# Self-attention with inverse sums from ScalarE, gates scaled on ScalarE, a reordered opening, and seven rebuilt weight parts

**Trace summary.** The page is one execution under the profiler, slowest core; times in us unless marked ns, Lnnn a source line. Parts: engine busy times, 40 slices in busy tenths (PEclk is TensorE's granted clock), DMA queues, the critical chain, the costliest instruction groups (busy, mean ns, idle before and its releaser), DMA issues. The chain is left out here.

```text
span 418.6 us, 5904 instructions; the slowest of 8 cores (409.8 to 418.6 us)
## 1 busy us (share of the span) xinstructions
PE 354.5 (85%) x1720; PEld 218.1 (52%) x1720; DVE 332.7 (79%) x491; ACT 140.0 (33%) x219; POOL 29.4 (7%) x51
## 2 busy tenths in 40 slices
PE   0897889759989999999998785058999999999995
PEld 0442338647766586658764652034333334377774
DVE  2187966997997999899987889669979999997322
ACT  0211111001113110311032130239968999883220
POOL 1002000000201020102013020200000010010000
PEclk9998998968989999999999699585599999999999
DMA  6758699671162022005024038569100000000001
GB/s 195 253 162 281 226 287 330 149 264 74 35 236 101 2 101 70 0 2 170 2 76 108 35 54 97 120 208 239 50 2 25 4 25 28 2 26 2 0 2 50
DMA packets 14834, 42.83 MB, mean 102 GB/s; under 512 B 5016, under 2 KB 5728, under 8 KB 12116
## 3 DMA queue, kind: packets, MB, share of 16 engines
q1 hardware_dynamic: 14228, 41.90, 33.7%
q10 hardware_dynamic: 576, 0.56, 0.5%
HBM read 35.31 MB, written 2.91 MB: 91 GB/s over the span
## 5 line engine op out<-in xcount | busy, mean ns | idle before, releaser
L986 PE MATMUL a_pj<-a_xT,ae_chunks 128*128 128x256 f32 x256 | 61.6, 399 | 1.7 <-DMA ae_chunks<-in_wqk 1.7
L986 PEld LDWEIGHTS a_pj<-a_xT,ae_chunks 128*128 128x128 f32 x256 | 50.3, 201 | 9.4 <-issue 2.1
L1913 DVE TENSOR_REDUCE x_mx<-x_pairs 128x2 f32<-128x1024 f32 x32 | 37.8, 1215 | 4.0 <-PE x_pairs L2060 4.0
L2103 PE MATMUL x_ps<-x_planes,q_identb 128*128 128x512 bf16 (+1 forms) x144 | 39.7, 373 | 0.2
L940 PE MATMUL a_pj<-ae_chunks,a_xT 128*128 128x512 f32 x64 | 32.5, 664 | 6.9 <-DMA ae_chunks<-in_wg 5.0
L1671 ACT ACTIVATE x_E<-x_pairs 128x1024 f32<-128x1024 f32 x32 | 32.3, 1031 | 7.2 <-PE x_pairs L2081 7.1
L940 PE MATMUL a_pj<-ae_wv,a_xT 128*128 128x512 f32 x64 | 29.2, 602 | 0.4 <-DVE a_rm L660 0.4
L2103 PEld LDWEIGHTS x_ps<-x_planes,q_identb 128*128 128x128 bf16 x144 | 13.2, 98 | 26.4 <-issue 20.1
L940 PEld LDWEIGHTS a_pj<-ae_chunks,a_xT 128*128 128x128 f32 x64 | 13.1, 212 | 24.6 <-issue 24.6
L660 DVE TENSOR_TENSOR a_rm<-a_pj,a_rope 128x1024 f32<-128x1024 f32 x16 | 19.5, 1217 | 6.2 <-PE a_pj L986 6.2
L2060 PE MATMUL x_pairs<-c_K,x_Q 53*128 53x512 f32 x64 | 19.0, 605 | 3.9 <-DMA x_Q<-xo_q_low 2.7
(11 more groups left out here) (209 smaller groups left out, 654.0 us busy)
## 6 DMA issues: line engine op xcount, KB each, us to landing
ae_chunks<-in_wqk SPq DMA_DIRECT2D x8, 1024.0 KB, 10.0
ae_chunks<-in_wg SPq DMA_DIRECT2D x4, 1024.0 KB, 9.6
ae_wv<-in_wv SPq DMA_DIRECT2D x4, 1024.0 KB, 8.7
a_wo<-in_wo SPq DMA_DIRECT2D x4, 1024.0 KB, 6.5
a_lev<-in_w SPq DMA_DIRECT2D x3, 704.0 KB, 6.6
a_aw<-in_w SPq DMA_DIRECT2D x3, 704.0 KB, 6.7
a_wt<-in_w SPq DMA_DIRECT2D x6, 352.0 KB, 3.0
weights_scratch<-a_wt SPq DMA_DIRECT2D x6, 352.0 KB, 3.9
```

The costliest lines, as they stand in the source:

```text
L986: last = mm(pj[:, j % 2, b * T:(b + 1) * T], w[:, c, j * P:(j + 1) * P], xT[:, c, :], start=c == 0, stop=c == C - 1)
L1913: V.reduce_max(mx[:, u % 2, at:at + 9:8], place_of("score", u, p), AX_X).then_inc(pm_done, 1)
L2103: step = mm(ps[:, 0, 0:c1 - c0], identb[:], plane(i, j)[:, c0:c1], start=j == 0, stop=j == STEPS - 1)
```

**Starting point.**

| | before |
|---|---|
| median of 4 runs | 419.0 us (417.9 to 420.15) |
| profiled execution | 420.14 us, span of its slowest core 418.6 us |
| spans of the cores | 409.8 to 418.6 us |
| mean granted clock of TensorE, core by core | 0.916 to 0.925 |
| TensorE matmul busy | 354.5 us, 85% |
| VectorE busy | 332.7 us, 79% |
| ScalarE busy | 140.0 us, 33% |
| GpSimd busy | 29.4 us, 7% |
| DMA | 42.83 MB, mean 102 GB/s |
| VectorE idle in the opening, waiting for raw weights (`a_lev`, `a_aw`) | 10.7 and 2.6 us |
| TensorE idle in the opening, waiting for gate weights | 5.0 us |
| TensorE idle ahead of cross-attention's first matmul | 14.2 us |
| one rebuilt part on VectorE, sum of its 25 steps | 18.5 us (the groups of its steps, over six parts) |

**Reference program.**

```python
x = x + attn(layernorm(x))        # 16 heads, DK = 128, M = 64 slots, T = 256
x = x + xattn(layernorm(x), ctx)  # 16 heads of 16
x = x + ffn(layernorm(x))         # w1, w2, w3 after nf4_roundtrip

# attn, after q, k (rope), v, and s = clip(hs @ Ws1.T @ Ws2.T + bs2, -32, 32)
es  = exp(s)
enz = exp(-cumlogsumexp(s))       # one over the running sum of es
A   = where(mask, q k^T * scale, 0)
ok  = enz * (A @ es)
qv  = softmax(ok)
W2  = where(mask, (qv * enz) @ es^T, 0)
o   = W2 @ v
o_n = o * rsqrt(mean(o * o) + EPS) * g_norm_weight
out = (o_n * silu(hs @ Wg.T)) @ Wo.T

# nf4_roundtrip: blocks of 64 are scaled by their largest value, each
# value goes to the nearest of 16 levels, times its requantised scale
```

**Modification.** The inverse of the running sums is no longer one reciprocal on VectorE: ScalarE takes the logarithm and the exponential of its negative, and VectorE corrects that by one Newton step of two products. The gates are first multiplied by the inverse root on ScalarE, in place, in eight instructions, and VectorE multiplies half a unit's output by them in one instruction. Loads of the opening are issued in another order, two rotated projections of unit 1 (`project_qk(1, 0)` and `project_qk(1, 1)`) and one rotation move into unit 0, and seven parts are rebuilt in self-attention instead of six, with the rebuilding steps spread anew. The two raw weight buffers of the opening use the rotation tile `rm` in place of the level tile. ScalarE's function tables are loaded by explicit instructions.

```diff
     return V.tensor_tensor(by_block(w), by_block(neg), of_part(nf4.deq, k), ALU.mult)
 
 
-ATT_PARTS = 6
+ATT_PARTS = 7
 CHUNK_SLOTS = 4
 
 
...
         qf, qi, smax = sb("qf", [SBP, 3, 2], BF16), sb("qi", [SBP, 3, 2]), sb("smax", [SBP, 3, 2])
 
 
-        half_raw = [nf4.lev[:].rearrange("p l n -> p (l n)"), aw[:].rearrange("p i c -> p (i c)")[:, 0:NFLAT // 4].bitcast(BF16)]
+        half_raw = [rm[:].rearrange("p a b t -> p (a b t)")[:, 0:NFLAT // 4].bitcast(BF16), aw[:].rearrange("p i c -> p (i c)")[:, 0:NFLAT // 4].bitcast(BF16)]
 
         def scale_tile(rows, dt, at=0):
             cols = rows[0:SBP, at:at + (384 if dt == F32 else 192)]
...
             load_raw(0)
             load_raw(1)
             load_chunk(1)
-            sp.dma_start(mask[:], a["causal"]).then_inc(late_in, 16)
+            load_part(0)
+            load_chunk(2)
             load_raw(2)
             load_raw(3)
-            load_chunk(2)
+            load_chunk(3)
+            sp.dma_start(mask[:], a["causal"]).then_inc(late_in, 16)
             sp.dma_start(m4[:], a["mask4"]).then_inc(m_in, 16)
             sp.dma_start(gn[:], a["gnorm"]).then_inc(late_in, 16)
             sp.dma_start(identb[:], a["identb"]).then_inc(late_in, 16)
             load_raw(4)
             load_raw(5)
-            load_chunk(3)
-            load_part(0)
+            load_v(0)
             load_part(1)
-            load_v(0)
+            load_chunk(4)
+            load_chunk(5)
 
             sp.wait_ge(scaler_done, SCALERS)
             sp.dma_start(scaler_dram.rearrange("i (p b) -> p i b", p=P), largest[:].rearrange("p (i b) -> p i b", i=3)).then_inc(flat_out, 16)
             sp.wait_ge(flat_out, 16)
             sp.dma_start(listed, scaler_dram.rearrange("i (p a b) -> p i a b", p=SBP, a=2)).then_inc(flat_in, 16)
-            load_chunk(4)
-            load_chunk(5)
+            load_chunk(6)
+            load_chunk(7)
             load_v(1)
-            load_chunk(6)
-            load_o(0)
-            load_chunk(7)
             sp.wait_ge(scale_step, SCALE_STEPS)
             sp.dma_start(deq_dram.rearrange("i (p a b) -> p i a b", p=SBP, a=2), rebuilt).then_inc(deq_out, 16)
             sp.wait_ge(deq_out, 16)
             sp.dma_start(nf4.deq[:].rearrange("p (i b) -> p i b", i=3), deq_dram.rearrange("i (p b) -> p i b", p=P)).then_inc(deq_in, 16)
+            load_o(0)
             load_o(1)
             sp.wait_ge(rows_step, 13)
             sp.dma_start(rows_dram.rearrange("r (p t) -> p r t", p=P), mrows[:].bitcast(F32)).then_inc(rows_out, 16)
...
                 act.wait_ge(qvT_ready, m + 1)
                 nc.scalar.activation(turned[:], pok[:, 0, :], ACT.Copy).then_inc(qvT_done, 1)
 
+            def inverse_guess(n):
+
+                act.wait_ge(cum_ready, n + 1)
+                after(act, prob_enz, n - 1)
+                nc.scalar.activation(enz[:, n % 2], ps[:, 0, :].rearrange("p (t m) -> p t m", t=4), ACT.Ln).then_inc(logs_done, 1)
+                act.wait_ge(logs_done, n + 1)
+                nc.scalar.activation(enz[:, n % 2], enz[:, n % 2], ACT.Exp, scale=-1.0).then_inc(guessed, 1)
+
+            def scaled_gates(m):
+                act.wait_ge(ors_done, m + 1)
+                for b in range(2):
+                    for i in range(4):
+                        t, head = i // 2, 4 * m + 2 * b + i % 2
+                        view = gs[:, t, head * P:(head + 1) * P]
+                        nc.scalar.activation(view, view, ACT.Copy, scale=ors[:, 4 * b + i:4 * b + i + 1]).then_inc(gates_scaled, 1)
+
             def squares(m):
                 after(act, ms_eps, m)
                 if m == 0:
...
                 if l >= 0:
                     take_out(l)
                 act.wait_ge(clipped, n + 1)
+                if n == 0:
+                    nc.scalar.preload_act_table_set("natural_log_exp_and_others")
                 nc.scalar.activation(es[:, n % 2], es[:, n % 2], ACT.Exp).then_inc(es_done, 1)
                 if m >= 0:
                     turned_ok(m)
...
                     turned_qv(m)
                 if n:
                     values(n, 0)
+                inverse_guess(n)
+                if n:
                     squares(m)
                     values(n, 1)
+                    scaled_gates(m)
 
             act.dma_start(ident[:], a["ident"]).then_inc(ident_in, 16)
             act.dma_start(ws1[:], a["ws1"]).then_inc(ws1_in, 16)
             act.dma_start(rope[:], a["tables"]).then_inc(const_in, 16)
+            nc.scalar.preload_act_table(ACT.Silu)
             take_x()
             for k in range(UNITS):
                 gate(k, 0)
...
                 V.tensor_tensor(dst[:, 1, :], rm[:, 1, 0], rm[:, 0, 1], ALU.add).then_inc(roped, 1)
 
             def inverse_sums(n):
-                dve.wait_ge(cum_ready, n + 1)
-                after(dve, prob_enz, n - 1)
-                V.reciprocal(enz[:, n % 2], ps[:, 0, :].rearrange("p (t m) -> p t m", t=4)).then_inc(enz_done, 1)
+
+                dve.wait_ge(guessed, n + 1)
+                total = ps[:, 0, :].rearrange("p (t m) -> p t m", t=4)
+                V.scalar_tensor_tensor(total, total, -1.0, enz[:, n % 2], ALU.mult, ALU.mult).then_inc(corrected, 1)
+                dve.wait_ge(corrected, n + 1)
+                V.scalar_tensor_tensor(enz[:, n % 2], total, 2.0, enz[:, n % 2], ALU.add, ALU.mult).then_inc(enz_done, 1)
 
             def a_evac(n, i):
                 dve.wait_ge(a_ready, 4 * n + i + 1)
...
                         view = gs[:, t, head * P:(head + 1) * P]
                         V.scalar_tensor_tensor(view, po[:, b, i * P:(i + 1) * P], ors[:, 4 * b + i:4 * b + i + 1], view,
                                                ALU.mult, ALU.mult).then_inc(og_done, 1)
+
+            def gated_half(m, b):
+                dve.wait_ge(gates_scaled, 8 * m + 4 * b + 4)
+                view = gs[:, :, (4 * m + 2 * b) * P:(4 * m + 2 * b + 2) * P]
+                V.tensor_tensor(view, po[:, b, :].rearrange("p (t n) -> p t n", t=TILES), view, ALU.mult).then_inc(og_done, 1)
 
             def add_out(l, t):
                 dve.wait_ge(y_ready, TILES * l + t + 1)
...
                 rotate(0, 3)
                 rebuild(1)
                 rope_add(0, 1)
-                rebuild(6)
+                inverse_sums(0)
+                rebuild(1)
                 a_evac(0, 0)
                 a_evac(0, 1)
-                inverse_sums(0)
+                rotate(1, 0)
+                rebuild(2)
                 a_evac(0, 2)
                 a_evac(0, 3)
                 rebuild(4)
...
                 m, l = n - 1, n - 2
                 clip(n)
                 rebuild(3)
-                rotate(n, 0)
+                if n > 1:
+                    rotate(n, 0)
                 rebuild(5)
                 if l >= 0:
                     add_out(l, 0)
...
                 rebuild(2)
                 w2_evac(m, 2)
                 w2_evac(m, 3)
+                rebuild(2)
                 inverse_sums(n)
+                rebuild(1)
                 mean_squares(m)
                 a_evac(n, 0)
                 a_evac(n, 1)
-                gated(m)
+                rebuild(3)
+                gated_half(m, 0)
                 rebuild(1)
+                gated_half(m, 1)
                 a_evac(n, 2)
                 a_evac(n, 3)
-                rebuild(3 if n == LAST else 6)
+                rebuild(4 if n == LAST else 7)
 
             variances()
             normalised()
             scalers(0)
             scalers(1)
             inverse_scalers(0)
+            scores_in()
+            rebuild(2)
             scalers(2)
+            rebuild(2)
             scalers(3)
-            scores_in()
+            rebuild(4)
             scalers(4)
             scalers(5)
             sums_of_scalers()
             inverse_scalers(1)
             inverse_scalers(2)
-            rebuild(8)
+            rebuild(9)
             rebuilt_scalers()
             rebuild(4)
             first_unit()
...
                 last.then_inc(o_ready, 1)
 
             def out_transposes(m):
-                pe.wait_ge(og_done, 8 * m + 8)
+                pe.wait_ge(og_done, 2 * m + (8 if m == LAST else 2))
                 for h in range(2):
                     for tt in range(4):
                         b, t = tt // 2, tt % 2
...
                 m, l = n - 1, n - 2
                 if n:
                     project_s(n)
-                    project_qk(n, 0)
+                    if n > 1:
+                        project_qk(n, 0)
                     ok(m)
                 if l >= 0:
                     project_out(l)
                 if m >= 0:
                     transposes_ok(m)
-                project_qk(n, 1)
+                if n != 1:
+                    project_qk(n, 1)
                 if m >= 0:
                     transposes_es(m)
                 project_qk(n, 2)
...
                 if m >= 0:
                     outputs(m, 0)
                     outputs(m, 1)
```

(13 more changed lines are left out.)

**Effect.** Change in run time: +2.0%.

The changed kernel is slower. Its time is 1.0203 of the kernel before (95% interval 1.0182 to 1.0224), with medians of 428.17 and 419.35 us. The comparisons and ratios leave disturbed runs out, while the medians printed with them do not, so the ratios are what to read.

The account below looks back on a forecast made before the run. TensorE and VectorE were taken to bound self-attention together, and TensorE, with ScalarE busy too, cross-attention. Sum: 419 - 6 (cross-attention) - 2 (opening) - 5 (unit 0) + 1 (hops and steps) = 407 us, 400 to 415 in eight cases of ten.

Parts of the forecast that it names:

- add hops through ScalarE: Self-attention: log, exponential and gate scaling add hops; with seven more steps in each of units 1 to 3, charged 1 us.
- The prediction's rival: Self-attention cannot hide 7.5 us, hops add 6, cross-attention returns 6 and opening 2: 424.5 us; slower given 0.06.
- 7.5 us net: Self-attention on VectorE: the seventh part's 18.5 us less 11 us saved; the remainder has to go into idle time.
- One saving: Self-attention gates: eight gatings, 2.2 us a unit, become two products, saving 0.8 us a unit, within 11 us in all.
- The opening: -2 us forecast: Opening: nine steps fill VectorE's raw-weight waits (10.7 and 2.6 us), earlier loads end TensorE's 5.0 us gate-weight waits; 2 us gained.
- Unit 0: -5 us forecast: Unit 0: two projections of unit 1 fill TensorE's stalls, the longest 4.4 us ahead of the second scores; 5 us gained.
- Cross-attention and the end: -6 us forecast: Cross-attention: 144 plane matmuls become 120, taking 6.6 us off TensorE and a share of ScalarE's counts; 6 us gained.

**Why the prediction was wrong.**

**The main cause.** The forecast was 407 us, faster by 12; the kernel came out slower by 2%. That it is slower at all comes from one place in ScalarE's queue. The eight gate scalings of a unit were issued behind the second evacuation of values, which waits for a projection of TensorE. With the two swapped and nothing else touched, the ratio to the kernel before goes from 1.0203 to 0.9995 (0.9967 to 1.0022). With the gates put back on VectorE instead it goes to 1.0076. In the changed kernel VectorE, whose program has other work behind the gates, stood idle for 6.1 us ahead of the gates in three units, and TensorE's transposes for 7.9 us behind it; with the swap these waits are 1.0 and 2.7 us. The seventh part is not the cause by itself: the changed kernel with six parts took 425.9 us beside 429.2 with seven (one run; some 422 by an estimate that takes out a late store), still above the 420.7 of the kernel before. The swap gives back the 2% but none of the 12 us: those were lost in the opening, in unit 0 and in cross-attention, as told below.

**The step that failed on it.** The prediction said that the log, the exponential and the gate scaling "add hops through ScalarE" and charged 1 us for this together with seven more rebuilding steps a unit. It priced no wait for what stands ahead of the hop in that engine's queue. The log and exponential hop was cheap: VectorE waited 0.6 us for it in all, in one unit. The gates' hop was not: with the scalings moved, the stages of units 1 and 2 and the end of self-attention took 7.6 us less. In place of the 1 us charged, the stages from unit 2's clip (VectorE's clamp of its scores) to cross-attention took 8.5 us more than before, 2.8 with the swap. The prediction's rival, 424.5 us, had 2 us of hops in each of three units, near the 7.6 us that came back, but as the price of hops and not of a place in a queue.

**VectorE's work was sized nearly rightly.** The forecast was 7.5 us net. One saving was counted too often, as the last unit keeps its old gating: by the groups of instructions the reciprocals saved 7.9 us and the gates 2.4, so 10.3 and not 11. From 20 us to the end of self-attention, the two stretches are these on the slowest cores, first of the kernel before and then of the changed one:

```profile
core 0: us, PE busy (x) PEld busy (x) DVE busy (x) ACT busy (x) POOL busy (x), PEclk, DMA share, GB/s
...
20.00:263.90 243.90, 212.58 (x986) 143.09 (x984) 213.22 (x318) 38.08 (x111) 21.22 (x27) 0.94 0.41 123
```

```profile
20.00:274.50 254.50, 216.20 (x983) 145.41 (x981) 219.43 (x329) 49.63 (x142) 23.09 (x27) 0.92 0.39 118
```

VectorE's busy time grew by 6.2 us, 213.2 to 219.4. But its idle time, which was to take this up, grew as well, from 30.7 us to 35.1. The two add up to the 10.6 us by which self-attention ended later. Taken on each core up to cross-attention's first statistics, the median idle time is 26.9 us before, 31.9 changed and 26.3 with the scalings moved.

**The opening: -2 us forecast, +4.9 measured.** The idle time that nine more rebuilding steps were to fill was mostly not there to fill. Of the 10.7 us of waits for raw weights, 8.7 are the wait for the very first load, and rebuilding can only start when the block maxima of the first two loads are taken and inverted. That wait is as long in the changed kernel, 9.7 us. The first two lines are the kernel before, the third is the changed one:

```profile
DVE a_largest L743 <- DMA a_lev<-in_w: 10.7, 3, 8.7
...
19.56 3.09 DVE L743 TENSOR_REDUCE a_largest<-a_lev 128x44 f32<-128x2816 bf16 x1 [8.69 <-DMA a_lev<-in_w]
```

```profile
DVE a_largest L773 <- DMA a_rm<-in_w: 9.7, 1, 9.7
```

Of 13.3 us of waits for raw weights 10.6 were left, for nine steps of some 6.7 us. Gate weights did arrive sooner: TensorE's waits for them fell from 5.0 to 1.1 us on the slowest core. Other waits took their place. The changed kernel's timelines of TensorE and VectorE:

```profile
47.67 0.56 PE L1104 MATMUL a_po<-a_part_sum,a_mask 128*128 128x3 f32 x2 [5.27 <-DVE a_part_sum L783]
```

```profile
46.99 0.43 DVE L783 TENSOR_REDUCE a_part_sum<-a_largest 128x3 f32<-128x264 f32 x1
...
61.13 0.55 DVE L811 TENSOR_TENSOR a_xs<-a_xs,a_mean 88x384 bf16<-88x384 f32 x1 [7.52 <-DMA a_xs<-scalers_scratch]
```

TensorE's queue holds the sum of the scalers between two gate projections, and eight rebuilding steps now stood ahead of it on VectorE, so TensorE waited 5.3 us. The scalers' round trip through memory then had two more 1 MB loads ahead of it: VectorE waited 7.5 us for it (2.8 before). With these two loads issued behind the trip instead, it took a median of 6.8 us and not 11.6, from the last scaler sum to the first reader. The opening by itself isn't the cause of the 2%: with the old opening alone the ratio was 1.0185, since the steps taken from the opening came back later. With the gates on VectorE the old opening took the ratio from 1.0076 to 1.0009.

**Unit 0: -5 us forecast, -3.2 measured over two stages.** The stall of 4.4 us ahead of the second scores was filled. The stage from the first rotation to unit 1's clip (VectorE's clamp of that unit's scores) went from 26.0 to 25.3 us. The stage behind it, which the two projections and the rotation had left, went from 43.1 to 40.6, and to 38.7 with the scalings moved. On the slowest core VectorE was busy for 25.1 of 26.0 us of the first stage before, so filling TensorE's stall there could not shorten it by 5 us.

**Cross-attention and the end: -6 us forecast, -2.9 measured.** The forecast took 6 us from TensorE's 144 plane matmuls of 39.7 us, with 6.6 for the 24 that went; the 120 left took 34.9 us, so 4.8 went. Cross-attention grew by 1.9 us and the feed-forward end shrank by 4.8. The net return is that of the part alone: the kernel before with a seventh part gave the same 112.1 and 37.8 us, and the changed kernel with six gave 110.8 and 42.6, where the kernel before has 110.1 and 42.6. Windows of 14 us, the third stretch of cross-attention by the same offsets: before, changed, before with seven parts, and changed with six (columns as above):

```profile
290.00:304.00 14.00, 13.49 (x52) 5.25 (x50) 13.38 (x18) 13.82 (x13) 0.00 (x0) 0.50 0.30 82
```

```profile
300.60:314.60 14.00, 11.10 (x43) 4.58 (x43) 12.77 (x15) 11.28 (x11) 0.00 (x0) 0.50 0.30 94
```

```profile
308.00:322.00 14.00, 9.32 (x38) 3.91 (x38) 12.47 (x14) 9.63 (x10) 0.00 (x0) 0.50 0.49 124
```

```profile
294.90:308.90 14.00, 12.92 (x52) 5.40 (x52) 12.94 (x18) 13.39 (x14) 0.00 (x0) 0.50 0.44 105
```

With six parts left TensorE is busy for 13.5 and 12.9 us of 14, with five for 11.1 and 9.3, all at a granted clock of 0.50, the 1.2 GHz level. The full level comes back later too: the next 10 us were granted 0.95 and 0.89 with six, and 0.72 and 0.60 with five. VectorE's timelines, of the kernel before and then of the changed one, show one likely reason:

```profile
276.66 1.62 DVE L140 TENSOR_TENSOR xr_raws<-xr_raws,n_inv 128x1408 bf16<-128x1408 bf16 x1
...
278.86 1.61 DVE L140 TENSOR_TENSOR xr_raws<-xr_raws,n_inv 128x1408 bf16<-128x1408 bf16 x1
...
281.78 9.14 DVE L1913 TENSOR_REDUCE x_mx<-x_pairs 128x2 f32<-128x1024 f32 x8 [0.71 <-PE x_pairs L2060]
```

```profile
292.35 9.14 DVE L1960 TENSOR_REDUCE x_mx<-x_pairs 128x2 f32<-128x1024 f32 x8
...
301.40 1.61 DVE L140 TENSOR_TENSOR x_third_raw<-x_third_raw,n_inv 128x1408 bf16<-128x1408 bf16 x1
```

The kernel before scales the raw weights of two parts ahead of eight reductions of maxima that take 9.1 us together. The changed kernel scales one (at 287.3 us), the next part's scaling stands behind the reductions, and ScalarE waited 2.0 us for it. That this order alone makes the 1.9 us was read from the traces and not tried.

**What stays open.** With the scalings moved, the changed kernel is level with the one before and not faster. What the opening costs there, and what the seventh part and the Newton step are each worth there, was not measured. The explicit loads of ScalarE's function tables and the raw weight buffers in the rotation tile were in every variant of the changed kernel and were not tried apart.

**What to carry to other kernels.**

When work moves to an engine with idle time, read its queue and not its busy share: what stands ahead of the new instruction, and what that waits for. An idle engine whose next instruction waits for TensorE is not free, and two engines that ran in order behind it can stop with it. Steps spread into an opening's gaps should stand behind whatever another engine or a round trip through memory waits for, and a gap counts only if the steps can already run in it.

**What the runs showed that was not expected.**

A seventh part cost the kernel before 3.5%, some 15 us, and the changed kernel 2 to 3 us (one run of 425.86 us with six parts), or some 7 by an estimate that takes a late store out of that run. In the kernel before, VectorE's busy time up to cross-attention grew by 16.8 us with the part, and its idle time did not shrink (26.9 and 29.4 us): rebuilding steps were the last thing that VectorE did there, and more of them went straight to the end. In the changed kernel with six parts VectorE was idle for 45.2 us, and had finished its last part at 243.6 us, while cross-attention began at 270.9 (slowest core). With the seventh it was idle for 31.9. So added work was dear where VectorE itself ended the stage, and cheaper where VectorE waited for something else at its end.

The late store was another wait of one queue, that of SyncE: the store of a finished part stood behind the transfers of the keys, and cross-attention began only 5.2 us after VectorE's last sum, for 1.6 us in the other kernels.

The old opening gave 0.2% by itself and 0.7% with the gates on VectorE. The intervals of the times leave open whether the two differ.

Issuing two loads later made the first trip of the scales 4.8 us shorter and the kernel 0.9% slower than the changed one (1.0295 and 1.0203 of the kernel before), as the second trip then came 8.2 us late for its reader on the slowest core.
